# First cross attention in row and column tiles of the PE array, with its scores made twice instead of turned

## The chip, the cores and the metric

The program runs on one core of one Trainium2 chip, in one launch. The metric is the device time in microseconds (us) of that core. All data are fp32. An fp32 product appears in the records as two MATMULs, each with its LDWEIGHTS: a count of 64 in the profile is 32 products of the program.

## The reference

The model is a decoder of two layers on x of shape 8 x 128 x 128 (8 batches, 128 positions, width 128) with a context of the same shape. The first layer is a random-feature attention with its feed-forward part, a cross attention with 16 heads, and a mixture of eight experts. The second is four layers of a spectral attention, a masked cross attention with 4 heads, and a routed expert. The change touches only the first cross attention:

```
x = x + L0_xattn(layernorm(x), ctx, ctx)

qh = (q @ Wq.T + bq).reshape(B, Nq, 16, 8)       # 16 heads of 8
kh, vh = the same from the context
attn = softmax(einsum('bhqd,bhkd->bhqk', qh, kh) * 8 ** -0.5)
out  = einsum('bhqk,bhkd->bhqd', attn, vh) -> (B, Nq, 128)
return out @ Wo.T + bo
```

The softmax runs over the 128 keys of each head and query.

## The kernel before, in words

The program is a chain of stages, each a block in which the five engines run their own instruction lists in order and meet at semaphores. Nothing plans the order: it is written out by hand in each engine's function. `stage_cross0` (L726) is the stage of the first cross attention. Its inputs are `xres` (128 positions x 8 batches x 128), the keys of all batches `x0kT` (width on the partitions, made by the stage before), the context and the weights.

*Start of the stage.* DVE takes the layer norm (`norm_vector`, L79) in two halves of four batches, POOL its root (`norm_pool`, L99). The PE makes the values (L870), runs one product that only keeps it busy (`keep_warm`, L62, CROSS0_FILLERS = 1), turns the normed rows (L111), and makes the queries (L877). ACT copies the turned rows (L118) and adds the bias to the queries (L833). POOL fills a column of ones in the values and begins with the masked keys (L768) as soon as it is done with the norm. DVE adds the bias to the values (L780) and the output bias to all of `xres` (L821).

*The loop.* The heads are 8 rows of the contraction, so each head's scores come from a product over all 128 rows in which the other heads' keys are zero. POOL makes that copy of the keys, `km`, 128 x (16 heads x 128), by one product with the head mask (L768). The function `batches` (L43) runs `slot(n, j)` on each engine. In slot n, the PE makes the scores of batch n+1 in four parts of four heads (L889, into banks 0 to 3), turns the exponentials of batch n (L896, 16 turns of 128x128, banks 4 and 5), and makes the numerators and denominators of batch n-1 (L904, 16 products with the turned exponentials as weights and 9 columns, 8 values and a one, moving; bank 6), then turns the result (L912) and multiplies it with Wo (L916). DVE takes the maximum of each part over the keys (L789), subtracts it (L791), takes the reciprocal of the 16 denominators of each query (L798), multiplies (L800), and adds the result to `xres` (L806). ACT takes the exponentials (L839, 512 columns), copies their turned form out of PSUM (L843) and the turned result (L848).

*What follows.* The next stage is the mixture of experts, which begins with the norm of `xres` and so after the last L806. The DMAs of its weights are issued on the SP queue at the start of `stage_cross0`. The weights of the cross attention are loaded at the program's start.

*Tiles elsewhere.* The last cross attention (`stage_cross1`) has four heads of 32. Its scores (L1857) contract over 32 rows per head, at partitions 0, 32, 64 and 96, and its attended values (L1863) have 32 output columns per head, written to four groups of 32 partitions of one bank. The profile prints them as 32\*128 and 128\*32.

Of the kernel before, what the change touches and what calls it, by code (L numbers as in the profile page):

```python
# [20 lines left out]
CROSS0_FILLERS, MOE_FILLERS, ROUTER_FILLERS = 1, 3, 3  # L21
# [100 lines left out]
def stage_performer(nc, S, A):  # L122
    with ExitStack() as ctx:
# [30 lines left out]
        with ExitStack() as c2:  # L154
# [15 lines left out]
            def _(sp):  # L170
# [550 lines left out]
XC = 4  # L721
XHC = XH // XC
DIVIDE, TURN_ATT, TAKE_ATT, OUTPUT, RESIDUAL = 1, 3, 2, 4, 3


def stage_cross0(nc, S, A):  # L726
    psum, ident, xres, xhat, xT = S.psum, S.ident, S.xres, S.xhat, S.xT
    with ExitStack() as c:
        sem = S.sem

        def sb(name, shape, dt=F32):
# [3 lines left out]
        vall = sb("x_v", [P, NB, XH, XD + 1])  # L735
        km = sb("x_km", [P, 2, XH, P])
        qTp = sb("x_qTp", [P, 2, P])
        mx = sb("x_max", [P, 2, XH])
        e, eT = sb("x_e", [P, 2, XH, P]), sb("x_eT", [P, 2, XH, P])
        rden, att, attT = sb("x_rden", [P, 2, XH]), sb("x_att", [P, 2, D]), sb("x_attT", [P, 2, P])  # L740
        N = Norm(sem, "x")
        ones_v, vps, vr, qps, qTr, xb = (sem(n) for n in (
            "x_ones", "x_v_psum", "x_v", "x_q_psum", "x_qT", "x_x_bo"))
        kmr, qpr, s_in, mxr, sub, ex, t_in, t_out, o_in, rd, o_out, at_in, at_out, y_in, y_out = (sem(n) for n in (
            "xl_km", "xl_qT", "xl_s_psum", "xl_max", "xl_e_sub", "xl_e", "xl_eT_psum", "xl_eT", "xl_o_psum", "xl_rden",
            "xl_att", "xl_attT_psum", "xl_attT", "xl_y_psum", "xl_x"))

        S0, E0, T0 = 2 * XC, XC, 2

        with nc.Block() as block:  # L750
# [4 lines left out]
            @block.gpsimd  # L755
            def _(pool):
                pool.memset(vall[:, :, :, XD:XD + 1], 1.0).then_inc(ones_v, 1)
                norm_pool(pool, S, N, EPS_OUTER)


                pool.sem_inc(s_in, S0)
                pool.wait_ge(S.kT_made, 2)
                pool.wait_ge(S.in_x0, 16 * 10)
                with pool.Fori(0, NB // 2) as i:
                    for j in range(2):
                        n = i * 2 + j
                        pool.wait_ge(s_in, n * XC + XC)
                        pool.tensor_tensor(  # L768
                            km[:, j], kT[:, bass.ds(n * P, P)].rearrange("p (o n) -> p o n", o=1).broadcast_to([P, XH, P]),
                            S.headmask[:, :, None].broadcast_to([P, XH, P]), ALU.mult).then_inc(kmr, 1)  # L770
                        pool.wait_ge(qTr, 2)
                        pool.tensor_copy(qTp[:, j], qT[:, bass.ds(n * P, P)]).then_inc(qpr, 1)  # L772

            @block.vector
            def _(dve):
                norm_vector(dve, S, N, xres, xhat)
                dve.wait_ge(S.in_x0, 16 * 10)
                for h in range(2):
                    dve.wait_ge(vps, h + 1)
                    dve.tensor_tensor(vall[:, HB * h:HB * h + HB, :, 0:XD],  # L780
# [3 lines left out]


                def shift(n, j, k):
                    s = psum[:, k].rearrange("p (h n) -> p h n", h=XHC)
                    dve.wait_ge(s_in, n * XC + (k + 1 + S0))
                    dve.tensor_reduce(mx[:, j, k * XHC:(k + 1) * XHC], s, AX.X, ALU.max).then_inc(mxr, 1)  # L789
                    dve.wait_ge(mxr, n * XC + (k + 1))  # L790
                    dve.tensor_tensor(e[:, j, k * XHC:(k + 1) * XHC], s,  # L791
                                      mx[:, j, k * XHC:(k + 1) * XHC, None].broadcast_to([P, XHC, P]),
                                      ALU.subtract).then_inc(sub, 1)

                def divide(n, j):
                    o = psum[:, 6, 0:XH * (XD + 1)].rearrange("p (h d) -> p h d", h=XH)
                    dve.wait_ge(o_in, n + 1)
                    dve.reciprocal(rden[:, j], o[:, :, XD]).then_inc(rd, 1)  # L798
                    dve.wait_ge(rd, n + 1)
                    dve.tensor_tensor(att[:, j].rearrange("p (h d) -> p h d", h=XH), o[:, :, 0:XD],  # L800
                                      rden[:, j, :, None].broadcast_to([P, XH, XD]), ALU.mult).then_inc(o_out, 1)

                def residual(n):
                    x = xres[:, one(n), :].rearrange("p o d -> p (o d)")
                    dve.wait_ge(y_in, n + 1)
                    dve.tensor_tensor(x, psum[:, 7, P:2 * P], x, ALU.add).then_inc(y_out, 1)  # L806

                def slot(n, j):
                    first, second, last = parts(n)
                    for k in range(XC):  # L810
                        if first:
                            shift(n + 1, 1 - j, k)
                        if last:
                            if k == DIVIDE:
                                divide(n - 1, 1 - j)
                            if k == RESIDUAL:
                                residual(n - 1)
# [1348 lines left out]
```

## Time and profile before

| | us |
|---|---|
| median of 3 runs | 747.83 |
| lowest, highest | 747.41, 752.41 |
| profiled execution: its own time | 749.33 |
| profiled execution: span | 747.5 |

Mean granted clock of the PE over the span: 0.897 of full speed. The stage of the first cross attention runs from about 211 to 314 us of the span. In the rows below, "psum<-x_km,x_qTp 128\*128 128x512" is a product with a stationary operand of 128 rows and 128 columns and 512 moving columns. PEld is the loading of weights, which overlaps with PE. What stands in square brackets is the idle time of the engine before the instruction, and what ended it. A granted clock of 1.00 is 2.4 GHz, 0.50 is 1.2 GHz.

### The profile page before, as it was taken

What the parts mean: (1) busy time and instruction counts of PE and PEld (TensorE: products, weight loads), DVE (VectorE), ACT (ScalarE), POOL (GpSimd) and SP (SyncE); (2) the same over time, 40 slices, a digit from 0 to 9 for tenths busy, and PEclk for the clock granted to TensorE, in tenths of its full rate; (3) what the DMA queues carried; (4) which work ended last, traced back from release to release, by engine and by line L of the source; (5) the groups of instructions that cost most, each with busy time, mean ns of one, the idle gap of its engine ahead of it and who ended that gap; (6) DMA issues with size and microseconds to landing.
All of it is one profiled execution on the core that took longest, in us unless ns stands there. A gap on an engine that the chain in (4) does not pass through costs nothing. (4 is left out here: it accounts for less than half of the span.)

```text
span 747.5 us, 8550 instructions
## 1 busy us (share of the span) xinstructions
PE 623.8 (83%) x2767; PEld 387.3 (52%) x2767; DVE 468.2 (63%) x841; ACT 317.4 (42%) x557; POOL 98.7 (13%) x127
## 2 busy tenths in 40 slices
PE   3997888986649889889999788999999999785446
PEld 3443576773525666746667554555455444343225
DVE  2566555546677666254445377988988987807654
ACT  2333243432315454142222263786776776223330
POOL 1011111202135440000000210101001001002110
PEclk9999999997989999589999866999999999898555
DMA  8000000000020000022220200000000000000000
GB/s 294 3 0 0 1 1 0 0 1 0 1 85 1 0 0 1 12 75 66 76 77 1 61 1 0 1 1 1 0 1 0 1 0 1 0 0 1 0 0 29
DMA packets 11277, 14.82 MB, mean 20 GB/s; under 512 B 2800, under 2 KB 7792, under 8 KB 11120
## 3 DMA queue, kind: packets, MB, share of 16 engines
q1 hardware_dynamic: 11248, 14.46, 6.1%
q8 instruction: 16, 0.26, 0.2%
q14 instruction: 13, 0.11, 0.0%
HBM read 13.93 MB, written 0.52 MB: 19 GB/s over the span
## 5 line engine op out<-in xcount | busy, mean ns | idle before, releaser
L1271 POOL TENSOR_TENSOR l_rs<-l_var,nhalf 128x4 f32<-128x4 f32 x16 | 18.9, 1181 | 225.0 <-ACT l_var L1450 125.6
L1002 ACT ACTIVATE m_sg<-psum 128x512 f32<-128x512 f32 x32 | 19.0, 597 | 58.4 <-PE psum L1101 58.4
L1037 DVE TENSOR_TENSOR m_fT<-m_sg,psum 128x512 f32<-128x512 f32 x32 | 21.9, 687 | 31.9 <-ACT m_sg L1002 31.8
L904 PEld LDWEIGHTS psum<-x_v,x_eT 128*128 128x128 f32 x256 | 34.6, 213 | 6.6 <-issue 6.2
L789 DVE TENSOR_REDUCE x_max<-psum 128x4 f32<-128x512 f32 x32 | 22.0, 689 | 22.7 <-PE psum L889 22.7
L839 ACT ACTIVATE x_e<-x_e 128x512 f32<-128x512 f32 x32 | 20.2, 630 | 36.3 <-DVE x_e L791 35.5
L1100 PE MATMUL psum<-xT,m_wg 128*128 128x512 f32 x64 | 33.9, 613 | 1.4 <-DVE m_fT L1037 1.4
L1109 PEld LDWEIGHTS psum<-m_wd,m_fT 128*128 128x128 f32 x256 | 30.8, 192 | 6.7 <-issue 6.7
L904 PE MATMUL psum<-x_v,x_eT 128*128 (+1 forms) x256 | 33.7, 269 | 0.2
L889 PE MATMUL psum<-x_km,x_qTp 128*128 128x512 f32 x64 | 32.3, 594 | 1.4 <-POOL x_qTp L772 1.4
L1101 PE MATMUL psum<-xT,m_wu 128*128 128x512 f32 x64 | 33.4, 604 | 0.0
L768 POOL TENSOR_TENSOR x_km<-x0kT,headmask 128x2048 f32<-128x2048 f32 x8 | 28.9, 3608 | 28.2 <-PE psum L889 28.2
L1109 PE MATMUL psum<-m_wd,m_fT 128*128 (+1 forms) x256 | 30.8, 275 | 0.0
L1414 ACT ACTIVATE l_q<-psum,l_ucol 128x512 f32<-128x512 f32 x24 | 16.3, 680 | 34.0 <-PE psum L1606 34.0
L1642 PE MATMUL psum<-l_xn,l_wf 128*128 128x512 f32 x64 | 29.4, 601 | 1.4 <-issue 1.2
L1606 PE MATMUL psum<-l_xn,l_wqkv 128*128 128x512 f32 x48 | 26.7, 700 | 3.3 <-issue 2.2
L1646 PE MATMUL psum<-l_g,l_wm 128*128 128x512 f32 x64 | 28.8, 592 | 0.0
L1473 ACT ACTIVATE l_g<-psum,l_bcol 128x512 f32<-128x512 f32 x32 | 22.0, 687 | 9.8 <-PE psum L1642 9.6
L244 DVE TENSOR_REDUCE p_diag<-p_sq 128x16 f32<-128x1024 f32 x8 | 9.8, 1220 | 25.3 <-ACT p_sq L314 25.3
L1594 PE MATMUL psum<-ident,l_rs 128*128 128x128 f32 x128 | 19.8, 302 | 6.1 <-POOL l_rs L1271 6.1
L1611 PE MATMUL psum<-l_xn,l_wqkv 128*128 128x512 f32 x48 | 24.8, 604 | 0.0
L1044 DVE SCALAR_TENSOR_TENSOR xres<-psum,m_r,xres 128x128 f32<-128x128 f32 x64 | 18.1, 344 | 10.1 <-PE psum L1109 10.1
(315 smaller groups left out, 1451.3 us busy)
## 6 DMA issues: line engine op xcount, KB each, us to landing
l_wqkv<-in_lwqkv_dram SPq DMA_DIRECT2D x4, 384.0 KB, 3.6
m_wg<-in_mwg_dram SPq DMA_DIRECT2D x8, 128.0 KB, 2.3
m_wu<-in_mwu_dram SPq DMA_DIRECT2D x8, 128.0 KB, 2.5
m_wd<-in_mwd_dram SPq DMA_DIRECT2D x1, 1024.0 KB, 6.2
l_wf<-in_lwf_dram SPq DMA_DIRECT2D x4, 256.0 KB, 4.0
l_wm<-in_lwm_dram SPq DMA_DIRECT2D x4, 256.0 KB, 4.1
xres<-in_x_dram SPq DMA_DIRECT2D x1, 512.0 KB, 3.6
p_wkT<-in_pwkT_dram SPq DMA_DIRECT2D x1, 512.0 KB, 4.1
```

Of the source, the lines that this page charges most:

```text
L768: pool.tensor_tensor(km[:, j], kT[:, bass.ds(n * P, P)].rearrange("p (o n) -> p o n", o=1).broadcast_to([P, XH, P]), S.headmask[:, :, None ...
L789: dve.tensor_reduce(mx[:, j, k * XHC:(k + 1) * XHC], s, AX.X, ALU.max).then_inc(mxr, 1)
L889: pe.matmul(psum[:, k], qTp[:, j], km[:, j, k * XHC:(k + 1) * XHC].rearrange("p h n -> p (h n)"), start=True, stop=True).then_inc(s_in, 1)
L904: m = pe.matmul(psum[:, 6, h * (XD + 1):(h + 1) * (XD + 1)], eT[:, j, h], vall[:, one(n), h].rearrange("p o d -> p (o d)"), start=True, st ...
L1100: pe.matmul(psum[:, h], wg[:, j, fb * P:(fb + 1) * P], xT[:, h * HALF:(h + 1) * HALF], start=True, stop=True)
L1101: pe.matmul(psum[:, 2 + h], wu[:, j, fb * P:(fb + 1) * P], xT[:, h * HALF:(h + 1) * HALF], start=True, stop=True).then_inc(gu, 1)
L1109: m = pe.matmul(psum[:, 4 + 2 * j + h, q * P:(q + 1) * P], fT[:, j, 2 * fb + h, q * P:(q + 1) * P], wd[:, one(e * MFB + fb), :].rearrange( ...
L1473: act.activation(gT[:, o, f], psum[:, (2, 4, 3, 5)[f]], ACT.Gelu, bias=bcol[:, m, LFC - LQB + f:LFC - LQB + f + 1]).then_inc(g_out, 1)
L1606: pe.matmul(psum[:, 1 + j], wqkv[:, l, 2 * j * P:(2 * j + 1) * P], xn[:, h], start=True, stop=True).then_inc(q_in, 1)
L1611: pe.matmul(psum[:, (4, 5, 1)[j]], wqkv[:, l, (2 * j + 1) * P:(2 * j + 2) * P], xn[:, h], start=True, stop=True).then_inc(q_in, 1)
L1642: pe.matmul(psum[:, (2, 4, 3, 5)[f]], wf[:, m, f * P:(f + 1) * P], xn[:, o], start=True, stop=True).then_inc(h_in, 1)
L1646: k = pe.matmul(psum[:, 0], wm[:, m, f * P:(f + 1) * P], gT[:, o, f], start=False, stop=(f == LFB - 1))
```

## The change

The heads are numbered h = 4t + g, so that head h has rows 32t + 8g to 32t + 8g + 7. For each group t of four heads the contraction is over 32 rows only, and the mask within a group has four columns instead of 16.

- *Scores* (`scores`): four products, one per t, each in its own 32 rows of the PE array, with queries as weights and the masked keys (4 x 128) moving, to banks 0 to 3. DVE takes the maxima from them and nothing else: the 4 subtractions are gone.
- *Turned scores* (`turned`): the same scores again with keys as weights and masked queries moving, so that the keys are on the partitions, to banks 4 to 7. Into the same banks four more products add minus the maxima: `turn_max` turns the maxima by a product with the identity (four column tiles), DVE multiplies them with minus a mask (`minus`, 128 x 512), and ones as weights add them up per head.
- *Exponentials*: ACT takes two of 1024 columns from PSUM and writes them in the turned form that the next product wants. The 16 turns and the 4 copies are gone.
- *Denominators and numerators* (`values`): ones (32 columns) as weights, exponentials moving, four column tiles; then 16 products with 32 weight columns (8 values and 24 zeros, `vpad`) and 128 moving columns, in column tiles. Numerators and denominators then both stand as 128 x 512: DVE's reciprocal and product work on 512 columns.
- *Output*: four products over t with Wo laid out to match (`x0wo`, 256 KB instead of 64), adding up in one bank. No turn of the result, no copy by ACT.
- *Order*: the loops are written out, in NB + 3 = 11 slots. In slot s the PE does scores(s), turned(s-1), values(s-2), output(s-3), turn_max(s); DVE does the four maxima of s, divide(s-2), residual(s-3), minus(s). Denominators, numerators and output use banks 0, 1 and 2 once the maxima have been read, so scores(s+1) wait for divide(s-2) and residual(s-3).
- *Start*: no filler product; the turns, copy and query product go half by half; POOL makes the first masked keys (512 columns instead of 2048) ahead of the norm; ACT fills the zeros of `vpad`.

The diff with the removed lines left out where the functions above show them:

```diff
...
-CROSS0_FILLERS, MOE_FILLERS, ROUTER_FILLERS = 1, 3, 3
+MOE_FILLERS, ROUTER_FILLERS = 3, 3
...
-                for i, n in enumerate("qkvo"):
+                for i, n in enumerate("qkv"):
...
+                load(sp, S.x0wo[:], A["x0wo"], S.in_x0)
...
+XT, XG = 4, 4
...
+    psum, ident, xres, xhat, xT, ones = S.psum, S.ident, S.xres, S.xhat, S.xT, S.ones
...
+        vpad = sb("x_v", [P, NB, XH, XG * XD])
+        km, qm, nm = sb("x_km", [P, 2, XG, P]), sb("x_qm", [P, 2, XG, P]), sb("x_nm", [P, 2, XG, P])
+        mx = sb("x_max", [P, 2, 2 * XH])
+        eT = sb("x_eT", [P, 2, XT, XG, P])
+        rden, att = sb("x_rden", [P, 2, XT, P]), sb("x_att", [P, 2, XT, P])
...
+        MAXT = 4
+        LAST = NB - 1
+        def den_bank(b):
+            return 4 if b == LAST else 0
+        def num_bank(b):
+            return 5 if b == LAST else 1
+        def out_bank(b):
+            return 6 if b == LAST else 2
...
             @block.sync
...
             @block.gpsimd
...
+                def masked(dst, src, b):
+                    return pool.tensor_tensor(dst[:, b % 2], src[:, None, b * P:(b + 1) * P].broadcast_to([P, XG, P]),
+                                              S.headmask[:, 0:XG, None].broadcast_to([P, XG, P]), ALU.mult)
+                def keys(b):
+                    if b > 1:
+                        pool.wait_ge(s_in, XT * (b - 1))
+                    masked(km, kT, b).then_inc(kmr, 1)
+                def queries(b):
+                    pool.wait_ge(qTr, 1 + b // HB)
+                    if b > 1:
+                        pool.wait_ge(b_in, XT * (b - 1))
+                    masked(qm, qT, b).then_inc(qmr, 1)
+                pool.memset(mx[:], 0.0).then_inc(zeros, 1)
...
+                keys(0)
+                norm_pool(pool, S, N, EPS_OUTER)
+                keys(1)
+                queries(0)
+                for b in range(1, NB):
+                    queries(b)
+                    if b + 1 < NB:
+                        keys(b + 1)
             @block.vector
...
+                def maximum(b, t):
+                    s = psum[:, t].rearrange("p (h n) -> p h n", h=XG)
+                    dve.wait_ge(s_in, XT * b + t + 1)
+                    dve.tensor_reduce(mx[:, b % 2, t * XG:(t + 1) * XG], s, AX.X, ALU.max).then_inc(mxr, 1)
+                def minus(b):
+                    dve.wait_ge(t_in, b + 1)
+                    if b > 1:
+                        dve.wait_ge(b_in, XT * (b - 1))
+                    dve.tensor_tensor(nm[:, b % 2], psum[:, MAXT, None, 0:P].broadcast_to([P, XG, P]),
+                                      S.headmask[:, XG:2 * XG, None].broadcast_to([P, XG, P]), ALU.mult).then_inc(nmr, 1)
+                def divide(b):
+                    j = b % 2
+                    dve.wait_ge(d_in, b + 1)
+                    dve.reciprocal(rden[:, j].rearrange("p t n -> p (t n)"), psum[:, den_bank(b)]).then_inc(rd, 1)
+                    dve.wait_ge(rd, b + 1)
+                    dve.wait_ge(v_in, b + 1)
+                    dve.tensor_tensor(att[:, j].rearrange("p t n -> p (t n)"), psum[:, num_bank(b)],
+                                      rden[:, j].rearrange("p t n -> p (t n)"), ALU.mult).then_inc(attr, 1)
+                def residual(b):
+                    dve.wait_ge(y_in, b + 1)
+                    dve.tensor_tensor(xres[:, b], psum[:, out_bank(b), 0:D], xres[:, b], ALU.add).then_inc(y_out, 1)
...
+                    dve.tensor_tensor(vpad[:, HB * h:HB * h + HB, :, 0:XD],
...
+                dve.wait_ge(zeros, 2)
+                for s in range(NB + 3):
+                    if s < NB:
+                        for t in range(XT):
+                            maximum(s, t)
+                    if s == 0:
+                        dve.tensor_tensor(xres[:], xres[:], S.x0rows[:, 1, None, :].broadcast_to([P, NB, D]), ALU.add).then_inc(xb, 1)
+                        dve.wait_ge(xb, 1)
+                    if 0 <= s - 2 < NB:
+                        divide(s - 2)
+                    if 0 <= s - 3 < NB:
+                        residual(s - 3)
+                    if s < NB:
+                        minus(s)
             @block.scalar
...
+                act.activation(vpad[:, :, :, XD:].rearrange("p b h d -> p (b h) d"),
+                               ones[:, None, 0:(XG - 1) * XD].broadcast_to([P, NB * XH, (XG - 1) * XD]), ACT.Copy,
+                               scale=0.0).then_inc(zeros, 1)
...
-                norm_scalar(act, S, N, 4, xT)
...
+                for h in range(2):
+                    act.wait_ge(N.turned, h + 1)
+                    act.activation(xT[:, h * HALF:(h + 1) * HALF], psum[:, 4 + h], ACT.Copy).then_inc(N.xT, 1)
...
+                for b in range(NB):
+                    for i in range(2):
+                        act.wait_ge(b_in, XT * b + 2 * i + 2)
+                        if b > 1:
+                            act.wait_ge(v_in, b - 1)
+                        act.activation(eT[:, b % 2, 2 * i:2 * i + 2].rearrange("p t g n -> p (t g n)"),
+                                       psum[:, 4 + 2 * i:6 + 2 * i].rearrange("p t n -> p (t n)"), ACT.Exp,
+                                       scale=float(XD) ** -0.5).then_inc(ex, 1)
             @block.tensor
...
+                def rows(t):
+                    return slice(t * 32, (t + 1) * 32)
+                def scores(b):
+                    pe.wait_ge(qTr, 1 + b // HB)
+                    pe.wait_ge(kmr, b + 1)
+                    if b > 2:
+                        pe.wait_ge(attr, b - 2)
+                    if b > 3:
+                        pe.wait_ge(y_out, b - 3)
+                    for t in range(XT):
+                        pe.matmul(psum[:, t], qT[rows(t), b * P:(b + 1) * P], km[rows(t), b % 2].rearrange("p g n -> p (g n)"),
+                                  start=True, stop=True).then_inc(s_in, 1)
+                def turned(b):
+                    j = b % 2
+                    pe.wait_ge(nmr, b + 1)
+                    pe.wait_ge(qmr, b + 1)
+                    if b:
+                        pe.wait_ge(ex, 2 * b)
+                    else:
+                        pe.wait_ge(qTr, 2)
+                    for t in range(XT):
+                        pe.matmul(psum[:, 4 + t], kT[rows(t), b * P:(b + 1) * P], qm[rows(t), j].rearrange("p g n -> p (g n)"),
+                                  start=True, stop=False)
+                    for t in range(XT):
+                        pe.matmul(psum[:, 4 + t], ones[rows(t), :], nm[rows(t), j].rearrange("p g n -> p (g n)"),
+                                  start=False, stop=True).then_inc(b_in, 1)
+                def values(b):
+                    j = b % 2
+                    pe.wait_ge(ex, 2 * b + 2)
+                    if b + 2 < NB:
+                        pe.wait_ge(mxr, XT * (b + 2) + 1)
+                    elif b < LAST:
+                        pe.wait_ge(attr, b)
+                    for g in range(XG):
+                        m = pe.matmul(psum[rows(g), den_bank(b)], ones[:, 0:32], eT[:, j, :, g], start=True, stop=True)
+                    m.then_inc(d_in, 1)
+                    if b + 2 < NB:
+                        pe.wait_ge(mxr, XT * (b + 2) + 2)
+                    for t in range(XT):
+                        for g in range(XG):
+                            m = pe.matmul(psum[rows(g), num_bank(b), t * P:(t + 1) * P], vpad[:, b, XG * t + g], eT[:, j, t, g],
+                                          start=True, stop=True)
+                    m.then_inc(v_in, 1)
+                def output(b):
+                    pe.wait_ge(attr, b + 1)
+                    if b + 3 < NB:
+                        pe.wait_ge(mxr, XT * (b + 3) + 3)
+                    elif b < LAST:
+                        pe.wait_ge(y_out, b)
+                    for t in range(XT):
+                        m = pe.matmul(psum[:, out_bank(b), 0:D], att[:, b % 2, t], S.x0wo[:, t], start=(t == 0), stop=(t == XT - 1))
+                    m.then_inc(y_in, 1)
+                def turn_max(b):
+                    pe.wait_ge(mxr, XT * (b + 1))
+                    if b:
+                        pe.wait_ge(ex, 2 * (b - 1) + 1)
+                    else:
+                        pe.wait_ge(N.xT, 2)
+                    for t in range(XT):
+                        m = pe.matmul(psum[rows(t), MAXT, 0:P], mx[:, b % 2], ident[:], start=True, stop=True)
+                    m.then_inc(t_in, 1)
...
-                keep_warm(pe, S, 7, CROSS0_FILLERS)
-                norm_tensor(pe, S, N, 4)
...
+                for h in range(2):
+                    pe.wait_ge(N.hat, h + 1)
+                    for i in range(HB):
+                        m = pe.transpose(psum[:, 4 + h, i * P:(i + 1) * P], xhat[:, HB * h + i], ident[:])
+                    m.then_inc(N.turned, 1)
...
+                pe.wait_ge(zeros, 2)
+                for s in range(NB + 3):
+                    if s < NB:
+                        scores(s)
+                    if 0 <= s - 1 < NB:
+                        turned(s - 1)
+                    if 0 <= s - 2 < NB:
+                        values(s - 2)
+                    if 0 <= s - 3 < NB:
+                        output(s - 3)
+                    if s < NB:
+                        turn_max(s)
...
+        S.x0w, S.x0cols, S.x0rows = sb("x0w", [P, 3, D]), sb("x0cols", [P, 2]), sb("x0rows", [P, 2, D])
...
+        S.headmask = sb("headmask", [P, 2 * XG])
+        S.x0wo = sb("x0wo", [P, XT, D])
...
+def head_masks():
+    p, g = np.arange(P)[:, None], np.arange(XG)[None, :]
+    own = (p // XD) % XG == g
+    minus = p % 32 == XG * (p // 32) + g
+    return np.concatenate([own.astype(np.float32), -minus.astype(np.float32)], 1)
...
-        "headmask": c(np.repeat(np.eye(XH, dtype=np.float32), XD, 0)),
+        "headmask": head_masks(),
...
-    for n in "qkvo":
+    for n in "qkv":
...
+    wo = np.zeros((XG, 32, XT, D), np.float32)
+    wo[:, 0:XD] = i["L0_xattn_Wo"].T.reshape(XT, XG, XD, D).transpose(1, 2, 0, 3)
+    r["x0wo"] = wo.reshape(P, XT, D)
...
```

## Rows read from the trace of the kernel before

**Rows 1.** The page's first part: busy us of each engine and share of the span
```profile
PE 623.8 (83%) x2767; PEld 387.3 (52%) x2767; DVE 468.2 (63%) x841; ACT 317.4 (42%) x557; POOL 98.7 (13%) x127
```

**Rows 2.** Windows: length, busy of PE, PEld, DVE, ACT, POOL, granted clock, DMA, GB/s
```profile
190.00:200.00 10.00, 6.93 (x50) 6.74 (x51) 7.16 (x21) 3.67 (x6) 1.15 (x2) 0.89 0.01 2
275.00:285.00 10.00, 9.40 (x59) 6.98 (x59) 5.88 (x11) 4.62 (x9) 3.59 (x2) 1.00 0.00 0
300.00:310.00 10.00, 9.90 (x47) 9.28 (x47) 0.84 (x3) 1.36 (x3) 0.00 (x0) 0.51 0.00 0
690.00:695.00 5.00, 2.69 (x20) 1.72 (x20) 3.18 (x9) 1.92 (x9) 0.53 (x2) 0.50 0.00 0
```

**Rows 3.** Waits, 225 to 300 us: total, times, longest
```profile
DVE x_max L789 <- PE psum L889: 22.7, 19, 2.8
```

**Rows 4.** Timeline inside the loop: start, length, engine, line, operation
```profile
245.27 0.29 DVE L806 TENSOR_TENSOR xres<-psum,xres 128x128 f32 x1
...
266.07 1.02 PE L889 MATMUL psum<-x_km,x_qTp 128*128 128x512 f32 x2
266.93 1.85 PE L904 MATMUL psum<-x_v,x_eT 128*128 x16
...
296.81 0.29 DVE L806 TENSOR_TENSOR xres<-psum,xres 128x128 f32 x1
```

**Rows 5.** Timeline of the stage's start, in order of time
```profile
215.44 3.61 POOL L768 TENSOR_TENSOR x_km<-x0kT,headmask 128x2048 f32<-128x2048 f32 x1
215.58 4.32 DVE L94 TENSOR_SCALAR xhat<-xres,mv,rstd 128x128 f32<-128x128 f32 x4 [0.25 <-POOL rstd L104]
...
221.02 1.21 DVE L821 TENSOR_TENSOR xres<-xres,x0rows 128x1024 f32<-128x1024 f32 x1
...
223.30 0.29 POOL L772 COPY x_qTp<-x_qT 128x128 f32 x1 [4.25 <-ACT x_qT L833]
...
223.85 1.10 PE L889 MATMUL psum<-x_km,x_qTp 128*128 128x512 f32 x2 [1.42 <-POOL x_qTp L772]
...
225.05 0.69 DVE L789 TENSOR_REDUCE x_max<-psum 128x4 f32<-128x512 f32 x1 [2.82 <-PE psum L889]
```

**Rows 6.** Timeline of the stage's end
```profile
304.39 6.99 PE L904 MATMUL psum<-x_v,x_eT 128*128 128x9 f32 x32
...
313.74 0.29 DVE L806 TENSOR_TENSOR xres<-psum,xres 128x128 f32<-128x128 f32 x1 [1.73 <-PE psum L916]
```

**Rows 7.** Groups by form: count, busy us, mean ns, idle before
```profile
L889 PE MATMUL psum<-x_km,x_qTp 128*128 128x512 f32 x64 | 32.3, 594 | 1.4 <-POOL x_qTp L772 1.4
...
L791 DVE TENSOR_TENSOR x_e<-psum,x_max 128x512 f32<-128x512 f32 x32 | 22.1, 691 | 1.1
...
L377 ACT ACTIVATE p_qfT<-psum,p_epsk 128x1024 f32<-128x1024 f32 x8 | 8.9, 1114 | 26.6 <-PE psum L498 26.6
```

**Rows 8.** Timeline of the last cross attention: tiled products and one full product
```profile
683.75 0.50 PE L1857 MATMUL psum<-y_qTp,y_kTp 32*128 32x128 f32 x8 [1.67 <-POOL y_qTp L1770]
...
688.99 0.66 PE L1863 MATMUL psum<-y_e,y_vn 128*32 128x128 f32 x8 [3.27 <-DVE y_vn L1802]
...
690.04 0.80 PE L1870 MATMUL psum<-y_w,y_oT 128*128 128x128 f32 x2 [0.40 <-ACT y_oT L1903]
...
690.77 0.81 PE L1857 MATMUL psum<-y_qTp,y_kTp 32*128 32x128 f32 x8
```

**Rows 9.** DVE's groups by form: reciprocals
```profile
L798 DVE RECIPROCAL x_rden<-psum 128x16 f32<-128x16 f32 x8 | 2.1, 258 | 13.1 <-PE psum L904 13.1
...
L433 DVE RECIPROCAL p_rden<-psum 128x12 f32<-128x12 f32 x8 | 1.9, 232 | 19.3 <-PE psum L505 19.3
...
L1800 DVE RECIPROCAL y_rsum<-y_sum 128x4 f32<-128x4 f32 x8 | 1.4, 178 | 12.1 <-ACT y_e L1898 12.1
...
L1977 DVE RECIPROCAL r<-r 128x8 f32<-128x8 f32 x1 | 0.2, 204 | 0.0
```

**Rows 10.** DMA issues: count, KB each, us to landing
```profile
x0w<-in_x0wo_dram SPq DMA_DIRECT2D x1, 64.0 KB, 7.0
```

More of the change, by code:

```diff
@@ L783, in _ @@
                                       ALU.add).then_inc(vr, 1)
[L786 to L817, printed above, removed]
@@ L819, in _ @@
-                dve.sem_inc(sub, E0)
-                dve.wait_ge(N.hat, 2)
-                dve.tensor_tensor(xres[:], xres[:], S.x0rows[:, 1, None, :].broadcast_to([P, NB, D]), ALU.add).then_inc(xb, 1)
-                dve.wait_ge(xb, 1)
-                for k in range(XC):
-                    shift(0, 0, k)
-                batches(dve, slot)
+                dve.wait_ge(N.hat, 2)
+                dve.wait_ge(zeros, 2)
[12 more added lines that the diff above has]
+                        minus(s)
@@ L846, in take_att @@
-                def take_att(n, j):
-                    act.wait_ge(at_in, n + 1)
-                    act.activation(attT[:, j], psum[:, 7, 0:P], ACT.Copy).then_inc(at_out, 1)
-                def slot(n, j):
-                    first, second, last = parts(n)
-                    for k in range(XC):
-                        if second:
-                            take(n, j, k)
-                        if first:
-                            exp(n + 1, 1 - j, k)
-                        if k == TAKE_ATT and last:
-                            take_att(n - 1, 1 - j)
@@ L860, in _ @@
-                for k in range(XC):
-                    exp(0, 0, k)
-                batches(act, slot)
+                for b in range(NB):
[6 more added lines that the diff above has]
+                                       scale=float(XD) ** -0.5).then_inc(ex, 1)
@@ L899, in values @@
-                def values(n, j, first, end):
-                    if first == 0:
-                        pe.wait_ge(t_out, n * XC + (XC + T0))
-                        pe.wait_ge(o_out, n + 1)
-                    for h in range(first, end):
-                        m = pe.matmul(psum[:, 6, h * (XD + 1):(h + 1) * (XD + 1)], eT[:, j, h],
-                                      vall[:, one(n), h].rearrange("p o d -> p (o d)"), start=True, stop=True)
-                    if end == XH:
-                        m.then_inc(o_in, 1)
@@ L935, in _ @@
-                pe.wait_ge(vr, 2)
-                pe.wait_ge(ones_v, 1)
-                pe.wait_ge(qTr, 2)
-                for k in range(XC):
-                    scores(0, 0, k)
-                batches(pe, slot)
+                pe.wait_ge(vr, 2)
+                pe.wait_ge(zeros, 2)
[10 more added lines that the diff above has]
+                        turn_max(s)
```

83 lines of the change are left out of this document (5 added, 78 removed).

## The prediction

> **What bounds the kernel now.** The page's first part has the PE array busy for 83% of the span [rows 1], but that is a mean over stages, so I read the first cross attention by windows. In its loop the PE is busy 9.40 of 10 us at granted clock 1.00, with DVE at 5.88, ACT at 4.62 and POOL at 3.59 [rows 2]: there the PE is the limit. The waits agree: DVE's maxima wait for scores, 22.7 us in all [rows 3]. The length of a batch comes from the residual add L806: 245.27 to 296.81 us are five batches, 10.31 us each [rows 4]. Ahead of the loop the first score product starts at 223.85, late because the second half of the layer norm takes 4.32 us while POOL's mask product of 3.61 us runs [rows 5]. Behind it the PE works alone at clock 0.51 [rows 2]: the last 32 records of L904 take 6.99 us, and the last residual starts at 313.74 [rows 6]. From first score to last residual's end: 313.74 + 0.29 - 223.85 = 90.2 us. This is the path that the change replaces.
>
> **What a product costs.** An fp32 product is two records. At 512 columns the two take 1.02 us [rows 4]; one has 0.59 with its tail [rows 7], so the second starts 0.43 after the first, the array time of one. At 128 columns with a weight load of 128, 16 records take 1.85, 0.12 each [rows 4].
>
> **Do tiles overlap?** The last cross attention has both kinds. Row tiles: 8 records of 128 columns take 0.50 us when nothing stands before them, and 0.81 right behind the full-array product L1870. Column tiles: 8 records take 0.66 us [rows 8], at clock 0.50 [rows 2]. A 512-column pass takes 0.43 us at clock 1.00, so a 128-column pass takes 0.21 at half of it (1.2 GHz), and eight in series would take 1.7 us. Four tiles cost about what one costs. I take 0.86 us for a group of four at 512 columns, and 0.16 (0.81 - 0.66) at each change of tile kind. The other end, no overlap, is 3.44 a group. The Trainium skill ("TensorE: Matmul & The Clock Gate", on packing small matmuls) gives measured gains of only 3.07 for four row tiles and 2.38 for three column tiles; by its 3.07 a group would cost 0.26 us more than mine and the stage about 6 us more. That is left out of the sum.
>
> **What goes, per batch.** 16 turns, 4 full score products, 16 products of 9 columns that each pay for full weight loads, a turn of the result; on DVE 4 subtractions; on ACT 4 exponentials and 4 copies of 512; on POOL the 2048-wide mask product.
>
> **What comes, per batch.** PE: scores 1 group (0.86), turned scores and minus the maximum 2 groups (1.72), denominators 1 group (0.86), numerators 16 products of 128 columns as 4 groups (0.86; 32 x 0.12 = 3.7 if none is hidden), output 8 full records (0.9), turn of the maxima 0.5 with its latency, four changes of kind (0.6): 6.3 us. ACT: 2 exponentials of 1024 from PSUM at 1.11, as L377: 2.2. POOL: 2 products of 128x512, 0.9 each as a quarter of the 3.61 [rows 5], and with 8.6 us a slot to do them in, off the path at twice that too. DVE: 4 maxima, the minus step and the final product at 0.69, as L791, the residual 0.29 [rows 4, 7], and **the reciprocal, now of 128x512 instead of 128x16.**
>
> **The reciprocal.** No row has 512 elements, so it is bounded. Read as any DVE operation (0.29 us at 128 elements, 0.69 at 512) it costs 0.7, the lower end; nothing excludes that but the rows that follow. But the reciprocals have a slope of their own: from PSUM 12 elements take 232 ns and 16 take 258, 6.5 ns an element; from SBUF 4 take 178 and 8 take 204, also 6.5 [rows 9]. From 0.26 us at 16: + 496 x 0.0064 = 3.4 us. I take 3.4, since the nearest rows are the same operation, and keep 0.7 as a rival. The Trainium skill ("VectorE: DVE Perf Modes", on the 8-slice pipeline) calls reciprocal an iterative divide with a repeat count of 8. At the 0.96 GHz that it gives, 8.3 ns an element is an estimate, 4.4 us in all, and the sum would be some 8 us more. Here the trace disagrees: its 6.5 is below that. By my sum DVE has 4.1 + 3.4 + 0.3 = 7.9 us of work a batch: it becomes the bound.
>
> **A slot in steady state**, from the end of a residual (t = 0), for which the next scores wait. First score record at 0.26 (POOL's end 223.59 to 223.85), first maximum 1.20 later (225.05) [rows 5], so 1.46; four maxima of 0.69 end at 4.22. On the PE the scores occupy the array to 1.12, the turned scores to 2.84, a change to 3.0; the denominators' last pass starts at 3.43, its 0.59 ends at 4.02, DVE sees it 0.18 later (as 223.85 + 0.43 + 0.59 to 225.05): 4.20. Reciprocal to 7.6, product to 8.3, residual to 8.6. Under it lie: the minus step (0.7, within the 1.46), the exponentials (3.1 to 5.3), the numerators, the output and the turn of the maxima (PE free at 6.4). If the reciprocal were gone, these come next. Period **8.6 us against 10.31**.
>
> **The whole path.** POOL meets the norm's second half only with a 0.9 us product, so that half ends near 217.3, 2.6 us earlier. Half by half, turn 0.7, copy 0.6 and query product 1.0 follow, and the first scores start near 220.4 (ACT's zero fill of 3072 columns, some 3.2 us from 211.4 on at 1.04 ns a column, is over before ACT's first copy). Slot 0: maxima end 224.4, the bias add of 1.21 [rows 5] ends 225.6, minus 226.3. Slot 1: its minus waits for the turned scores, one exponential of 1.11 and a turn, and ends 231.3. Slot 2: denominators 234.7, reciprocal 238.1, product 238.8. Slot 3, the first whole one: 247.4. Slots 4 to 7: + 4 x 8.6 = 281.8. Slot 8: minus 0.7, turned scores 2.0, denominators 1.4, divide and residual 4.4: 290.3. Slot 9, a bare divide: 294.4. Slot 10: 8 output records at the lower clock, 0.22 each as in the tail [rows 6], with latency and residual 2.5: 296.9. Against 314.03 this is **17.1 us less**. The stage behind it starts at the lower clock now, and I take nothing there. Wo grows from 64 to 256 KB; today it lands in 7.0 us at the span's start [rows 10], long before this stage, so it costs nothing; its cover gone, it would be a few us once. The loops become written-out code of 160 PE records a batch for 154: nothing, as the later layers are written out too; the uncovered cost would be a PE waiting for issue. Sum: 749.33 - 17.1 = 732.2 for the profiled execution, the median stands 1.5 below it: **731**.
>
> **Rivals.**
> 1. *The reciprocal costs 0.7 us.* Then the PE's 6.4 us decide a slot; each of eight divides gives 2.2 more, 18 in all: 713. The four rows of reciprocals speak against it, but none is wide.
> 2. *Tiles overlap in part.* Row tiles are shown at more than the lower clock, column tiles only at it. If column tiles run in series, the denominators end 2.6 later and numerators (3.4), output and turn end at 11.7: 3.1 more in six slots, 750. Halfway: 740.
> 3. *The clock* (ends slower than before). The PE would be busy 6.3 of 8.6 us instead of 9.4 of 10, idle 2.2 in one piece. At 1.2 GHz scores end 0.9 later, turned scores 1.7, denominators 0.9: the period is 12.2, 3.6 more in six slots and about 8 in the ramps: 761. Once more than half of slots 3 to 7 show 0.5 the gain is gone. For it: 300 to 310 has the PE busy 9.90 of 10 at 0.51, so busy records are no assurance. Against it: 190 to 200 has 6.93 of 10 at 0.89 [rows 2].
>
> **How the numbers follow.** The forecast has 0.62. Its own range is 724 to 738: numerators with nothing hidden bring the period to 9.5 (+5), the slope of the reciprocal read as 6.0 or 7.0 is 2 us either way, the start and the tail are known to 3 us each. Rival 1 has 0.07, rival 2 0.18, rival 3 0.13. About 1% (under 740.4, over 755.3) is what a measurement can tell. Faster: 0.62 + 0.07 + half of rival 2 = 0.78; within: the other half, 0.09; slower: 0.13. The range 720 to 750 holds the forecast and rival 2 and leaves out the 0.20 of rivals 1 and 3.
>
> **What would show it.** Reciprocals of 3.4 us; four score records that start within 0.1 us of each other; residuals 8.6 us apart, first scores near 220.4; granted clock near 1.00 in slots 3 to 7. Reciprocals of 0.7, tile records that start 0.4 apart, or 0.5 in the loop would make the forecast wrong, each by its rival's price.

## The result, and the profile after

| | before | after |
|---|---|---|
| median of 5 runs, us | 747.83 | 742.14 (739.54 to 743.10) |
| profiled execution, us | 749.33 | 742.72 |
| its span, us | 747.5 | 740.9 |
| granted clock over the span | 0.897 | 0.882 |

The five times of the kernel before go from 747.41 to 752.41. The ratio of the times is 0.9902 (95% interval 0.9875 to 0.9928). So the gain is real, but it is 5.7 us where 17 were forecast. The time lies above the forecast's own case (724 to 738), though inside the stated range of 720 to 750, and within the 1% that the prediction called "within" (740.4 to 755.3).

The span fell by 6.6 us. The stage itself, from its first DVE instruction to the end of its last residual, went from 102.6 us (211.44 to 314.03) to 94.7 us (212.30 to 307.01). Ahead of it 0.9 us were added and behind it 0.4, in code that is the same; in the profiles of all the runs below the stage begins anywhere from 208.97 to 212.30, so these say nothing about the change. The first rows are the timeline of one steady slot of the changed kernel, PE, DVE and ACT, which answers to [rows 4]; L816 is the residual, L876 the scores, L796 the maxima, L888 and L891 the turned scores and minus the maxima, L859 the exponentials, L902 and L908 denominators and numerators, L808 and L811 the reciprocal and the product with it, L919 the output and L929 the turn of the maxima.

```profile
261.42 0.28 DVE L816 TENSOR_TENSOR xres<-psum,xres 128x128 f32<-128x128 f32 x1
...
261.85 1.64 PE L876 MATMUL psum<-x_km,x_qT 32*128 32x512 f32 x8 [2.18 <-DVE xres L816]
263.19 2.00 PE L888 MATMUL psum<-x_qm,x0kT 32*128 32x512 f32 x8
263.43 2.48 DVE L796 TENSOR_REDUCE x_max<-psum 128x4 f32<-128x512 f32 x4 [1.13 <-PE psum L876]
264.90 1.50 PE L891 MATMUL psum<-x_nm,ones 32*128 32x512 f32 x8
266.33 1.06 PE L902 MATMUL psum<-x_eT,ones 128*32 128x512 f32 x8
266.43 1.94 ACT L859 ACTIVATE x_eT<-psum 128x1024 f32<-128x1024 f32 x2 [8.10 <-PE psum L891]
267.21 1.06 PE L908 MATMUL psum<-x_eT,x_v 128*32 128x128 f32 x32
267.46 3.36 DVE L808 RECIPROCAL x_rden<-psum 128x512 f32<-128x512 f32 x1 [1.55 <-PE psum L902]
268.20 1.16 PE L919 MATMUL psum<-x0wo,x_att 128*128 128x128 f32 x8
269.29 0.43 PE L929 MATMUL psum<-ident,x_max 128*32 128x128 f32 x8
270.86 0.69 DVE L811 TENSOR_TENSOR x_att<-psum,x_rden 128x512 f32<-128x512 f32 x1
271.47 0.28 DVE L816 TENSOR_TENSOR xres<-psum,xres 128x128 f32<-128x128 f32 x1
```

The reader is to see three things. The reciprocal takes 3.36 us. Residuals are 10.05 us apart (261.42 to 271.47), not 8.6. And the same four tiles of 512 columns take 1.06 us as denominators, but 1.64 to 2.00 as scores and turned scores. The windows of this slot, which answer to [rows 2], say why: the columns are length, busy of PE, PEld, DVE, ACT, POOL, granted clock, DMA share, GB/s.

```profile
261.70:265.70 4.00, 3.85 (x20) 2.03 (x24) 2.87 (x5) 0.00 (x0) 0.00 (x0) 0.58 0.00 0
265.70:269.70 4.00, 4.00 (x64) 2.20 (x56) 2.45 (x2) 1.94 (x2) 2.04 (x2) 0.99 0.02 4
269.70:271.70 2.00, 0.01 (x3) 0.00 (x0) 1.97 (x4) 0.00 (x0) 0.00 (x0) 1.00 0.00 0
...
275.00:285.00 10.00, 7.82 (x87) 4.21 (x84) 7.48 (x10) 1.94 (x2) 1.04 (x1) 0.84 0.01 2
```

Each of the slots 3 to 8 has such a stretch of the lower clock. It lies on the scores, the turned scores and minus the maxima, which stand ahead of the denominators for which the reciprocal waits. In the idle piece itself (269.70 to 271.70) the clock still reads 1.00; it falls when the PE is back at work, as the single microseconds show. A window of ten us shows it only as 0.84.

```profile
261.70:262.70 1.00, 0.85 (x8) 0.69 (x12) 0.60 (x1) 0.00 (x0) 0.00 (x0) 0.83 0.00 0
262.70:263.70 1.00, 1.00 (x8) 0.49 (x7) 0.27 (x1) 0.00 (x0) 0.00 (x0) 0.50 0.00 0
```

### The profile page after: what moved, and what is told of

Its sections match the earlier page's. It is cut to its first block and busy times, and to the rows that moved or that the text cites. A ratio compares the mean times of both kernels' runs of the same rounds, so it can differ in the third digit from the quotient of the medians.

```text
span 740.9 us, 8513 instructions
## 1 busy us (share of the span) xinstructions
PE 606.7 (82%) x2933; PEld 359.2 (48%) x2933; DVE 474.0 (64%) x817; ACT 296.7 (40%) x502; POOL 84.2 (11%) x127
## 5 line engine op out<-in xcount | busy, mean ns | idle before, releaser
L859 ACT ACTIVATE x_eT<-psum 128x1024 f32<-128x1024 f32 x16 | 15.5, 1021 | 58.7 <-PE psum L891 58.7
L808 DVE RECIPROCAL x_rden<-psum 128x512 f32<-128x512 f32 x8 | 26.9, 3356 | 12.8 <-PE psum L902 12.8
L796 DVE TENSOR_REDUCE x_max<-psum 128x4 f32<-128x512 f32 x32 | 19.9, 683 | 10.7 <-PE psum L876 10.7
L360 POOL TENSOR_TENSOR p_kf<-p_kf,p_epsk 128x1024 f32<-128x1024 f32 x8 | 15.1, 1892 | 70.2 <-ACT p_kf L364 70.2
L1606 PEld LDWEIGHTS psum<-l_ev,l_sq 128*128 128x128 f32 x128 | 16.4, 200 | 12.9 <-ACT l_sq L1460 6.8
L1612 PEld LDWEIGHTS psum<-ident,l_rs 128*128 128x128 f32 x128 | 17.4, 207 | 8.6 <-POOL l_rs L1289 8.4
```

The lines of the kernel that those rows point to most:

```text
L796: dve.tensor_reduce(mx[:, b % 2, t * XG:(t + 1) * XG], s, AX.X, ALU.max).then_inc(mxr, 1)
L808: dve.reciprocal(rden[:, j].rearrange("p t n -> p (t n)"), psum[:, den_bank(b)]).then_inc(rd, 1)
L1612: m = pe.matmul(psum[:, bank, k * P:(k + 1) * P], rs[:, o, k:k + 1].broadcast_to([P, P]), ident[:], start=True, stop=True)
```

## The experiments

Each is compared with the runs of the kernel before on the same chip; the ratios are to that kernel, for which the changed kernel has 0.9902.

**e1_fill: is it the clock?**

```diff
                     if s < NB:
                         turn_max(s)
+                    if 2 <= s < NB:
+                        keep_warm(pe, S, 3, 2)
```

> The changed kernel with two more 512-column products of no use (ident by context, bank 3) on the PE after turn_max in slots 2 to 7, that is in the 2.2 us in which it idles under the reciprocal. Theory (the idle lowers the granted clock for about 3.4 us of each 10.05 us slot, and these lie on scores and turned scores): granted clock near 1.00 in the loop, residuals 8.6 us apart, time 742.1 - about 6 x 1.45 = 733.5. Rival (the slot is long because of something fixed in the tiled products, such as changes of tile kind, and the clock is beside the point): residuals stay 10.05 us apart or more, 742 or above.

Measured: 731.54 us, ratio 0.9779 (0.975 to 0.9809). The timeline of the PE over one slot, then a window:

```profile
253.79 1.14 PE L876 MATMUL psum<-x_km,x_qT 32*128 32x512 f32 x8 [0.26 <-DVE xres L816]
254.73 1.06 PE L888 MATMUL psum<-x_qm,x0kT 32*128 32x512 f32 x8
255.59 1.06 PE L891 MATMUL psum<-x_nm,ones 32*128 32x512 f32 x8
256.58 1.06 PE L902 MATMUL psum<-x_eT,ones 128*32 128x512 f32 x8
257.46 1.06 PE L908 MATMUL psum<-x_eT,x_v 128*32 128x128 f32 x32
258.45 1.16 PE L919 MATMUL psum<-x0wo,x_att 128*128 128x128 f32 x8
259.54 0.43 PE L929 MATMUL psum<-ident,x_max 128*32 128x128 f32 x8
259.89 1.98 PE L62 MATMUL psum<-ctxT,ident 128*128 128x512 f32 x4
262.14 1.14 PE L876 MATMUL psum<-x_km,x_qT 32*128 32x512 f32 x8 [0.26 <-DVE xres L816]
```

```profile
265.00:275.00 10.00, 9.74 (x124) 5.15 (x124) 8.67 (x11) 3.56 (x4) 1.04 (x1) 1.00 0.01 2
```

More work on the PE, 1.98 us a slot of it, makes the slot 1.70 us shorter: 8.35. Nothing else of the slot is changed, and every tiled group of 512 columns now takes 1.06 to 1.14. So the lower clock costs 1.70 us a slot: the time from the first score to the first denominator falls from 4.48 us (261.85 to 266.33) to 2.79 (253.79 to 256.58). The stage is 82.8 us (209.67 to 292.46) against 94.7. Of these 11.9 us, 1.7 come from the stage's start, where no product was added (see e4_startfill below); the other 10 come from the slots. That is the gain that was missing there, and it is shown.

**e8_fill1: how much of it is needed?** The same with `keep_warm(pe, S, 3, 1)`.

> The changed kernel with one product of no use instead of e1_fill's two, so that the PE idles about 1.2 us a slot instead of 0.3. Theory (the clock goes by what the PE does, not by its being exactly at the end of a slot): if one is enough, residuals 8.35 apart and 731 to 732 as e1_fill; if not, 10.05 and 742, and anything between if the clock falls in some slots only. Rival (e1's gain came from the products' position before the scores): the same 8.35 with the clock low.

Measured: 731.65 us, 0.9769 (0.9734 to 0.9803), residuals 8.35 apart.

```profile
265.00:275.00 10.00, 8.88 (x122) 5.09 (x115) 8.67 (x10) 3.24 (x4) 0.60 (x1) 1.00 0.01 2
```

One product is enough, and leaves the PE idle 1.12 us ahead of the scores (0.26 and the other product's 0.86). Since the clock reads 1.00, the rival's second half, the same gain at a low clock, is out.

**f1_early: is it the idle piece, or the slot as a whole?** In `values`, behind the wait for the maxima:

```diff
                     if b + 2 < NB:
                         pe.wait_ge(mxr, XT * (b + 2) + 1)
+                        keep_warm(pe, S, 0, 2)
```

> The changed kernel with the same two products of no use as e1_fill in the same six slots, but ahead of the denominators (into bank 0), where they lie on the path; the PE still idles 2.2 us in one piece under the reciprocal. Theory A (the idle piece itself lowers the clock): granted clock 0.8 to 0.85 in the loop as in the changed kernel, residuals 10.05 + 1.7 = 11.8 apart, 742.1 + 6 x 1.7 = 752. Theory B (it is what the PE does over a whole slot that counts): granted clock near 1.00, residuals 8.35 + 1.72 = 10.1 apart, 742.

Measured: 745.33 us, 0.9964 (0.9946 to 0.9982). The scores still start after an idle piece of 2.18 us, as in the changed kernel, but the clock holds:

```profile
263.56 1.14 PE L876 MATMUL psum<-x_km,x_qT 32*128 32x512 f32 x8 [2.18 <-DVE xres L816]
264.49 1.07 PE L888 MATMUL psum<-x_qm,x0kT 32*128 32x512 f32 x8
```

```profile
265.00:275.00 10.00, 7.82 (x88) 4.08 (x84) 7.06 (x9) 1.94 (x2) 2.04 (x2) 1.00 0.01 2
```

Residuals are 10.26 apart: 8.35 and the 1.91 that the products add on the path. So theory A, that the idle piece by itself brings the clock down, falls; what the PE does in the rest of the slot counts. Which quantity of that work decides is not shown. The busy share is no guide either: 7.82 of 10 us here at 1.00, and 7.82 of 10 in the changed kernel at 0.84, where part of the busy time is only the records' being longer. The total is 3 us above what theory B gave. The profile has them in the stage, 97.7 us against the changed kernel's 94.7: 2.1 of them lie ahead of the first residual, in the slots in which the pipeline fills, and 0.9 in the four steady slots.

**e3_norecip: what does the reciprocal cost?** `dve.reciprocal(...)` becomes `dve.tensor_scalar(..., 1.0, None, ALU.mult)`.

> The changed kernel with the reciprocal of 128x512 replaced by a multiplication with 1 of the same shape (so the division is left out of the computation). Theory (DVE's 3.36 us reciprocal sets the slot, and by the PE's idle under it also the clock): the operation takes about 0.7 us, the PE no longer idles, granted clock near 1.00, slots of about 6.5 us set by the PE, 714 to 716. Rival (reciprocal and clock are separate matters, the clock stays low for a third of the slot): slots of 10.05 - 2.7 = 7.35, 721.

Measured: 717.88 us, 0.9586 (0.9538 to 0.9634). The operation takes 692 ns, residuals are 6.29 apart, the loop's clock is 1.00. The PE-bound slot of rival 1 was put at 6.4, and here the PE is busy 9.19 of 10 us (265 to 275). So DVE's 3.36 us set the slot, and through the gap on the PE also its clock: 10.05 - 6.29 = 3.76 us for an operation made 2.66 shorter. With e1_fill the 3.76 come apart: 1.70 are the clock (10.05 to 8.35) and 2.06 the operation itself (8.35 to 6.29). The total is 2 us above the forecast of 714 to 716.

**e5_ln: the reciprocal on ACT.** The reciprocal is taken from DVE's list, and ACT does, between the two exponentials of the next batch:

```diff
+                    act.activation(r, psum[:, den_bank(b)], ACT.Ln).then_inc(lns, 1)
+                    act.wait_ge(lns, b + 1)
+                    act.activation(r, r, ACT.Exp, scale=-1.0).then_inc(rd, 1)
```

> The changed kernel with the reciprocal moved to ACT as exp(-ln(den)), two activations of 512 columns between the two exponentials of a slot. Theory: DVE has 4.5 us of work a slot, ACT 3.4, the PE 6.3 without a gap to wait in, so the clock stays near 1.00 and slots are 6.5 us: 714 to 717. Rival: Ln and Exp need different tables and each slot loads them twice at 1.28 us: ACT has 2.6 us more, the product comes later, slots of 7 to 8 us: 719 to 727.

Measured: 741.71 us, 0.9919 (0.9887 to 0.9951), residuals 10.25 apart. That misses both the theory (slots of 6.5 us, 714 to 717) and the rival (7 to 8 us, 719 to 727). ACT's timeline has the rival's two table loads, and they cost more than it said, for the product on DVE waits for both:

```profile
263.84 1.28 ACT L858 ACT_TABLE_LOAD   x1
265.13 0.60 ACT L858 ACTIVATE x_rden<-psum 128x512 f32<-128x512 f32 x1
265.75 1.28 ACT L860 ACT_TABLE_LOAD   x1
267.04 0.63 ACT L860 ACTIVATE x_rden<-x_rden 128x512 f32<-128x512 f32 x1
```

From den to its inverse this is 3.8 us, no less than DVE's 3.36, and the PE idles 2.43 us in one piece a slot, at a clock of 0.83 (265 to 275).

**e9_fullden: do column tiles overlap at the full clock?** In e1_fill, `ones[:, 0:32]` to `psum[rows(g), ...]` becomes `ones[:]` to `psum[:, ...]`.

> The kernel e1_fill with the four denominator products on the full array (128 columns of ones as weights, all written to the same 128 partitions, so three quarters of the denominators are those of another head) instead of in four column tiles: the same four products of 512 columns, one behind the other. Theory (column tiles run at once also at the full clock): the group takes 3.44 us plus its tail instead of 0.86, the reciprocal starts 2.6 later, residuals 8.35 + 2.6 = 10.95 apart, 731.5 + 8 x 2.6 = 752. Rival (tiles save little): residuals stay within 1 us of 8.35.

Measured: 748.59 us, 0.9998 (0.9969 to 1.0027), residuals 10.95 apart.

```profile
255.38 3.70 PE L902 MATMUL psum<-x_eT,ones 128*128 128x512 f32 x8
```

The same eight records take 3.70 us on the full array and 1.06 in column tiles, and the slot is longer by just that 2.6 us. Four column tiles cost what one product costs. The slot is as forecast, the total 3 us under the 752 that were expected. Undoing this one group gives back all that the change and the filler had won.

**e6_deep and e7_deepfill: take the scores' wait away.** ACT copies numerators and denominators to SBUF, the next scores wait for the copy, and the divide moves one slot back. In slot s DVE then takes the maxima of s, the reciprocal of s-3, the residual of s-4, the product of s-3 and minus(s):

```diff
+                def copy_out(b):
+                    act.wait_ge(v_in, b + 1)
+                    if b > 1:
+                        act.wait_ge(attr, b - 1)
+                    act.activation(nd[:, b % 2]..., psum[:, den_bank(b):den_bank(b) + 2]..., ACT.Copy).then_inc(cpd, 1)
...
                     if b > 2:
-                        pe.wait_ge(attr, b - 2)
-                    if b > 3:
-                        pe.wait_ge(y_out, b - 3)
+                        pe.wait_ge(cpd, b - 2)
+                    if b > 4:
+                        pe.wait_ge(y_out, b - 4)
...
```

> The changed kernel one slot deeper: ACT copies numerators and denominators (1024 columns, about 1.0 us) to SBUF in the slot in which they are made, the next scores wait for that copy and for the residual of an earlier batch instead of the product, and DVE takes the reciprocal, then the residual, then the product. The scores no longer wait for the end of the divide, so DVE runs without a gap: 2.5 + 3.36 + 0.28 + 0.69 + 0.68 = 7.5 to 7.7 us a slot and the PE idles 1.2 us. Theory (the idle lowers the clock, and a shorter one may not): if the granted clock stays at 1.00, slots of 7.7, 742.1 - 7 x 2.35 + one slot more in the ramp = 728 to 730; if it falls, the PE's 1.7 us more are still under DVE's work in part, slots of 8 to 9, 733 to 738. Rival (the clock was not the cause of e1's gain but the extra products' timing): slots of 9 us or more whatever the clock shows.

> The kernel e6_deep with one product of no use (0.86 us of the PE) after turn_max in slots 2 to 7. Theory: granted clock 1.00, DVE-bound slots of 7.7 us, 728 to 730, the same as e6_deep if that kept its clock and up to 8 us less if it did not. Rival (PE-bound already): the product lengthens the slot by 0.5 us or more, 3 us above e6_deep.

Measured: e6_deep 726.68 us, 0.9707 (0.9669 to 0.9745), residuals 7.17 apart; e7_deepfill 725.58 us, 0.9696 (0.9653 to 0.9739), which can't be told from it; its residuals are 7.17 to 7.60 apart. A window of e6_deep:

```profile
265.00:275.00 10.00, 7.60 (x96) 4.05 (x94) 9.92 (x12) 3.73 (x4) 0.00 (x0) 1.00 0.01 2
```

DVE is busy 9.92 of 10 us, and the clock holds without a filler, with the PE busy 7.60 of 10 and idle 0.58 and 0.75 us ahead of the scores of two slots in a row. So only here is DVE by itself the bound: its work is 7.17 us a batch, and the other 1.2 us of e1_fill's slot were the wait of the scores for the end of the divide. These are the fastest kernels of the study with the whole computation, 22 to 24 us below the one before.

**e4_startfill and f2_best: the ends of the stage.** e4 puts the filler of the old kernel back in front of the turns; f2 is e7_deepfill with that, and with two fillers in each of slots 8 to 11.

> The changed kernel with the one 512-column product of the kernel before put back on the PE ahead of the turns at the stage's start. Theory (without it the clock is low at the first query product, which took 2.07 us): query products take 1.0 us each, the first scores come 1 to 1.5 us earlier, the slots are unchanged, 741. Rival: the product only delays the turns, the first scores come up to 1 us later, 742 to 743.

> The kernel e6_deep with products of no use: one at the stage's start, one after turn_max in slots 2 to 7, and two in each of the slots 8 to 11, where the PE idles under bare divides. Theory: the loop is bound by DVE at 7.2 us a slot as in e6_deep (clock already 1.00 there, nothing to gain), the start saves up to 1.7 us where the clock was low, the output products of the last slots and the next stage's first products run at the full clock, 1 to 3 us: 722 to 725. Rival (the last fillers only delay what follows): 726 to 728.

Measured: e4_startfill 741.83 us, 0.9908 (0.9872 to 0.9944); f2_best 728.98 us, 0.975 (0.9728 to 0.9773). For e4_startfill the total can't decide between 741 and its rival's 742 to 743, since its runs go from 737.40 to 743.37. f2_best is a miss: the forecast was 722 to 725, and it is 2 to 3 us slower than e6_deep and e7_deepfill, though the ends of the intervals touch. In f2 the stage's output and the next stage's first products do run at the full clock, as forecast, and its stage takes 79.0 us like e7's, but what follows the stage takes 436.6 us for e7's 433.3. The next stage begins with L83 on DVE, in e7_deepfill 0.92 us after the end of the last residual (288.48), in f2_best 2.28 us after it (289.13), when the last useless products are done:

```profile
289.40 0.87 DVE L83 BATCH_NORM_STATS2 stats<-xres 128x6 f32<-128x128 f32 x4 [0.91 <-PEq L2134]
```

```profile
288.64 1.88 PE L62 MATMUL psum<-ctxT,ident 128*128 128x512 f32 x4
...
291.41 0.87 DVE L83 BATCH_NORM_STATS2 stats<-xres 128x6 f32<-128x128 f32 x4 [2.28 <-PEq L2135]
```

That is 1.4 of the 3.3 us, and it is the rival: the last fillers delay what follows. Another 1.3 us are lost in the next 20 us, where the lower clock comes later than in e7, on the next stage's large products:

```profile
295.00:305.00 10.00, 8.16 (x29) 5.47 (x30) 3.85 (x17) 3.00 (x5) 0.44 (x1) 0.69 0.27 92
```

That the clock is the whole of these 1.3 us is not shown, and the last 0.6 stay open. At the start, in the nine profiles without a filler there, the first maximum comes either 11.74 us after the stage's first instruction (changed kernel, e3, e6, f1) or 10.06 to 10.07 (e1, e5, e7, e8, e9), according to whether the clock is low when the query products come (the first takes 2.07 us or 1.12); the two with a filler have 10.3 and 10.4. Two profiles don't settle that the filler makes the difference.

## Why the prediction was wrong, by its own steps

**The slot in steady state was the step that failed.** It gave 8.6 us and put the cost of the PE's idle piece, through the clock, at nothing; it is 1.70 us a slot. The sum has the clock at 1.00, which rival 3 doubted only as a whole ("half of slots 3 to 7 show 0.5"). What the trace shows is a third way: part of each slot at 1.2 GHz, 0.84 in a window, on the groups that stand ahead of the denominators. The slot's points, in us from the end of the residual, with those of e1_fill, whose clock is 1.00:

| | forecast | changed kernel (from 261.70) | e1_fill (from 253.65) |
|---|---|---|---|
| first maximum | 1.46 | 1.73 | 1.27 |
| end of the maxima | 4.22 | 4.21 | 3.75 |
| denominators start | 3.0 | 4.63 | 2.93 |
| reciprocal starts | 4.20 | 5.76 | 4.06 |
| end of the next residual | 8.6 | 10.05 | 8.35 |

The lower clock costs 1.70 us ahead of the denominators, and the forecast's other terms were 0.25 too long together. That the end of the maxima came out right is luck: at the full clock it is 0.47 us earlier, and four maxima take 2.48 us, not 2.76.

**Where the 10.5 us went** that lie between the forecast of -17.1 and the span's -6.6. First residual's end after the stage's start: forecast 36.0 us, measured 39.4, of which 1.6 up to the first maximum and 1.8 in slots 0 to 3. Slots 4 to 7: forecast 34.4, measured 40.2, so 5.8. Slots 8 to 10: 15.1 and 15.2, which again is luck: slot 8, with the lower clock on its turned scores, took 9.6 us for 8.5, and slot 10 1.3 for 2.5, since its output products, forecast at the lower clock, ran at the full one (8 records in 1.16 us). In the same code ahead and behind: 0.9 and 0.4.

**The reciprocal (3.4 us from [rows 9], measured 3.36)** was right; rival 1 is out. Rows of 4 to 16 elements gave the slope for 512: (3356 - 258) / 496 is 6.2 ns an element. The estimate of 4.4 us, from the repeat count of 8 and the 0.96 GHz of the Trainium skill ("VectorE: DVE Perf Modes", the 8-slice pipeline and Specifications), is too high by 1.0 us. That DVE "becomes the bound" was right in that its reciprocal lengthens the slot (e3_norecip), but not by itself: its work is 7.17 us a batch (e6_deep; the prediction says 7.9, and its terms add up to 7.8), and the slot is a chain through both engines.

**The tiles (0.86 us a group [rows 8])** were right: 1.06 us with the tail, for row and column tiles, at the full clock; rival 2 is out. By the 3.07 for four row tiles in the Trainium skill ("TensorE: Matmul & The Clock Gate", Part 3: Packing small matmuls) a group would be 1.12 us by estimate; in e1_fill the groups of row tiles start 0.94 and 0.86 apart. For column tiles e9_fullden shows 3.70 against 1.06, each with its tail.

**The rest.** A change of tile kind was costed at 0.16 us; from the last L891 to L902 in e1_fill 0.99 us pass against 0.86 between groups of one kind, 0.13. ACT's exponentials, POOL's products of 1.04 us and the larger Wo were off the path, as said. The start came out at 10.06 us to the first maximum where the clock was up, forecast 10.2, and 1.7 more where it was not. The 1.04 ns a column at which ACT's zero fill was put is shown by no run: 3072 columns took 2.76 us, 0.90 a column, and were done at 215.04, before ACT's first copy at 217.46 all the same. The 154 PE records a batch of the kernel before are a wrong reading: with the loads there are 118, since a turn leaves one MATMUL and not two (L896: 128 records for 8 batches of 16 turns). The 160 of the changed kernel cost nothing that shows: from 240 to 300 us the PE waits only for DVE.

**The chance.** The clock as a rival had 0.13 and was costed all or nothing at 761. Its partial form lay between, and with a gap of 2.2 us in its own sum the prediction had, in hindsight, more reason to doubt the clock than anything else. The row that was read against it, 6.93 of 10 busy at 0.89 [rows 2], was itself a window with a part at the lower clock in it, and with the same order of events: the PE idles, and the clock falls once it is back at work.

```profile
195.00:196.00 1.00, 0.00 (x0) 0.00 (x0) 0.70 (x3) 0.60 (x1) 0.00 (x0) 1.00 0.00 0
...
197.00:198.00 1.00, 1.00 (x9) 1.00 (x9) 0.96 (x5) 0.00 (x0) 0.00 (x0) 0.85 0.02 8
198.00:199.00 1.00, 1.00 (x7) 1.00 (x7) 0.64 (x6) 0.00 (x0) 0.19 (x1) 0.50 0.06 16
```

## What to carry to other kernels

An edit that moves the bound from the PE to another engine can open a gap on the PE in every turn of the loop. Here the clock that this cost was paid by the PE work at the head of the next turn, which is on the path. So split the window of one turn into its pieces before trusting a mean of 0.84. Then either fill the gap, here by one useless product a turn (10 us), or, better, take away the wait that makes it (15 us). A reciprocal should be taken where the fewest columns hold it: widening it from 16 to 512 columns cost 3.1 us a batch, more than the 1.85 us of the turned scores and minus the maxima (254.73 to 256.58 in e1_fill) that replaced the turns. Useless products at the end of a stage delay the next one (f2_best, 1.4 us).

## What the runs showed of the hardware that was not expected

- The granted clock fell once in each slot of 10.05 us, although the PE never idled longer than 2.2 us in one piece, and it did not fall in slots of 10.26 us with the same idle piece and 1.9 us more of products (f1_early), nor in slots of 7.17 us with 0.75 us idle ahead of the scores (e6_deep). In the slots of 10.05 us it read 1.00 while the PE idled and 0.50 only when the PE was back at work.
- Adding 1.98 us of products to a slot made it 1.70 us shorter (e1_fill).
- A logarithm and an exponential on ACT in turn loaded a table of 1.28 us each time, 16 loads in 8 batches (e5_ln).
- The reciprocal of 128x512 takes 3.35 us from SBUF (e6_deep) and 3.36 from PSUM (changed kernel).
